# Local attention: which engine writes the masks into the score banks

### What is the reference?

```python
sim = jnp.einsum('bhnqd,bhnkd->bhnqk', bq, bk) * DIM_HEAD ** (-0.5)
sim = jnp.where(allow[None, None], sim, NEG)
attn = jax.nn.softmax(sim, axis=-1)
out = jnp.einsum('bhnqk,bhnkd->bhnqd', attn, bv)
```

### Which lines change?

The mask products stay for unit 0. For every other unit TensorE waits on a new semaphore, and ScalarE copies `windowf` from SBUF into both score banks right after the two exponentials of the unit before, ahead of its evictions `b_mixed` and `b_valued`.

```diff
             def b_scores(u):
                 if u > 0:
-                    pe.wait_ge(exp_in, 2 * u)
-                for h, odd in ((0, 0), (1, 1), (0, 1), (1, 0)):
-                    rows = slice(DH * h, DH * (h + 1))
-                    pe.matmul(ps[W * odd:W * (odd + 1), 4 + h, :], identb[rows, rows],
-                              (windowb if odd == h else windowx)[rows, :], start=True, stop=True)
+                    pe.wait_ge(mask_in, 2 * u)
+                else:
+                    for h, odd in ((0, 0), (1, 1), (0, 1), (1, 0)):
+                        rows = slice(DH * h, DH * (h + 1))
+                        pe.matmul(ps[W * odd:W * (odd + 1), 4 + h, :], identb[rows, rows],
+                                  (windowb if odd == h else windowx)[rows, :], start=True, stop=True)
...
+            def b_masks(u):
+                for h in range(2):
+                    act.wait_ge(exp_in, 2 * u + h + 1)
+                    act.activation(ps[:, 4 + h, :], windowf[:], ACT.Copy).then_inc(mask_in, 1)
...
                 b_exp(u, 0)
                 b_exp(u, 1)
+                if u + 1 < NU:
+                    b_masks(u)
                 if u > 0:
                     b_mixed(u - 1)
```

More of the change, by code:

```diff
@@ L364, in build @@
         norm_in = sem("norm_in")
+        mask_in = sem("mask_in")
         pT_out = sem("pT_out")
```

### What does the profiler show before the change?

The page is one execution under the profiler, slowest core; times in us unless marked ns, Lnnn a source line. Parts: engine busy times, 40 slices in busy tenths (PEclk is TensorE's granted clock), DMA queues, the critical chain, the costliest instruction groups (busy, mean ns, idle before and its releaser), DMA issues.

```text
span 723.5 us, 16674 instructions
## 1 busy us (share of the span) xinstructions
PE 682.9 (94%) x5792; PEld 546.4 (76%) x5792; DVE 484.8 (67%) x1041; ACT 406.2 (56%) x1488; POOL 258.2 (36%) x382
## 2 busy tenths in 40 slices
PE   4899999999999989999999999999899999999895
PEld 3677888887887666777777877788688788788674
DVE  6533333338888578877777777667778778877663
ACT  3354444442222466577667767767666766756751
POOL 2130000000000479767676767313545344333110
PEclk9999999999999999999999999999899999999999
DMA  8802000000000232233333333312656455545432
GB/s 252 323 1 65 1 0 0 0 0 0 0 0 1 59 90 60 78 90 78 95 83 86 83 84 86 86 38 74 194 175 197 154 171 168 159 143 166 132 108 67
DMA packets 66617, 65.97 MB, mean 91 GB/s; under 512 B 12368, under 2 KB 52400, under 8 KB 65904
## 3 DMA queue, kind: packets, MB, share of 16 engines
q1 hardware_dynamic: 60320, 45.90, 23.1%
q0 software_dynamic: 6224, 19.14, 7.5%
HBM read 29.50 MB, written 18.61 MB: 66 GB/s over the span
## 4 chain that ended last, share of the span: by engine, by line
PE 59%; POOL 10%; issue 9%; POOLq 8%; DVE 6%; ACT 4%; SPq 1%; DMA 1%; DVEq 1%; ACTq 0%
PE ps L833 10%; PE ps L845 9%; PE ps L1160 7%; PE ps L1094 6%; POOLq L649 6%; PE ps L1144 6%; PE ps L1135 6%; PE ps L820 4%; PE ps L814 4%; POOL early L641 3%; POOL stage L667 3%; ACT stage L1388 2%; POOLq L651 2%; POOL stage L648 2%; POOL early L660 2%
## 5 line engine op out<-in xcount | busy, mean ns | idle before, releaser
L1456 ACT ACTIVATE early<-ps,nmC 128x128 f32<-128x128 f32 (+1 forms) x224 | 77.7, 360 | 57.0 <-DVE nmC L1853 55.0
L641 POOL TENSOR_TENSOR early<-stage 128x512 f32<-128x512 f32 x64 | 86.5, 1373 | 54.9 <-DVE stage L1745 39.8
L1388 ACT ACTIVATE stage<-ps,nmB 128x128 f32<-128x128 f32 x256 | 90.2, 381 | 19.7 <-DVE nmB L1778 18.7
L845 PE MATMUL ps<-stage 128*128 128x128 f32 (+2 forms) x448 | 86.1, 321 | 1.2 <-DVE stage L1639 1.2
L833 PE MATMUL ps<-stage,early 128*128 128x128 f32 (+2 forms) x448 | 87.0, 323 | 0.0
L833 PEld LDWEIGHTS ps<-stage,early 128*128 128x128 f32 x448 | 65.9, 193 | 24.5 <-issue 15.5
L845 PEld LDWEIGHTS ps<-stage 128*128 128x128 f32 x448 | 65.5, 191 | 12.1 <-issue 1.9
L1634 DVE COPY stage<-ps 128x512 f32<-128x512 f32 x32 | 22.1, 692 | 70.5 <-PE ps L820 70.1
L1333 ACT ACTIVATE stage<-ps 128x512 f32<-128x512 f32 x64 | 31.4, 491 | 65.2 <-PE ps L833 65.2
L1395 ACT ACTIVATE stage<-ps 128x512 f32<-128x512 f32 x64 | 35.3, 595 | 49.7 <-PE ps L1004 49.7
L603 POOL COPY gscr<-early 128x128 f32 (+1 forms) x8 | 2.4, 295 | 169.3 <-PE ps L814 169.2
(11 more groups left out here) (217 smaller groups left out, 1492.2 us busy)
## 6 DMA issues: line engine op xcount, KB each, us to landing
early<-early SPq DMA_DIRECT2D x256, 64.0 KB, 2.0
early<-prows SPq DMA_DIRECT2D x128, 64.0 KB, 2.1
prows<-stage POOLq DMA_DIRECT2D x24, 256.0 KB, 2.6
prows<-early POOLq DMA_DIRECT2D x24, 256.0 KB, 2.6
cos<-prows SPq DMA_DIRECT2D x64, 64.0 KB, 2.3
krows<-stage POOLq DMA_DIRECT2D x8, 320.0 KB, 2.7
stage<-krows SPq DMA_DIRECT2D x32, 80.0 KB, 2.4
x<-in_x SPq DMA_DIRECT2D x4, 256.0 KB, 3.8
```

The lines of the kernel that those rows point to most:

```text
L641: pool.tensor_tensor(to, a, b, (ALU.subtract, ALU.add)[f]).then_inc(rot_in, 1)
L845: t = pe.matmul(ps[:, b, q0:q1], vN[:, b % 2, m, :], simA[:, b % 2, s, at:at + q1 - q0], start=False, stop=False, skip_group_check=True)
L1388: t = act.activation(pB[:, u % 2, at, :], ps[:, 4 + h, i * P:(i + 1) * P], ACT.Exp, bias=nmB[:, u % 2, at:at + 1], accum_out=rsB[:, u % 2, ...
L1456: act.activation(pC[:, n % 2, hg, 0:m], ps[:, 5 + k, hg * P:hg * P + m], ACT.Exp, bias=nmC[:, k, hg:hg + 1], accum_out=rsC[:, k, hg:hg + 1])
```

### How long did it take before?

| | |
|---|---|
| time, median of three | 720.5 us |
| span of the profiled execution | 723.5 us |
| local attention, first to last mask product | 251.6 to 472.8 us |
| TensorE busy, whole span | 682.9 us, 94% |
| VectorE busy | 484.8 us, 67% |
| ScalarE busy | 406.2 us, 56% |
| GpSimd busy | 258.2 us, 36% |
| TensorE's granted clock, 210 to 390 us | 1.00 |

### Faster or slower?

The edit cost 0.53% of the run time.

The changed kernel took 725.89 us (median of 17 runs, 722.97 to 729.95), beside 722.14 us (718.32 to 724.64) for the kernel before in as many runs. The ratio is 1.0053, 95% interval 1.0036 to 1.0070: slower by 0.53%, 3.8 us. Two runs of the kernel before beside the last two experiments, at granted clocks of 0.75 and 0.90, took 874.5 and 760.3 us and are left out of every ratio and median.

A forecast was written before the change was run, and what follows sets the result against it. The prediction took the loop of exponentials, scores, turned probabilities and next exponentials as close to setting the period in the local-attention units. Later scores, 0.25 us x 31 = 7.8 us, gave 728 us, between 716 and 739.

The forecast's parts named there:

- the cause named: ScalarE's two added copies per unit, 1.08 us, stand between last exponential and next scores, and ahead of two evictions.
- TensorE waits for the exponentials, so its products aren't what fills the units: Ahead of the mask products in the local-attention units, TensorE sat idle 22.1 us in 25 units, waiting for ScalarE's exponentials.
- bounded at 7.4 us in the forecast: Removing four 64x512 mask products from TensorE in 31 units saves at most 0.24 us each, 7.4 us.
- The scores begin 0.25 to 0.85 us later: Scores start 0.25 us later in the unit printed, 0.85 us later in the 25 units where TensorE was already waiting.
- A net 0.25 us for each of 31 units: Most local-attention units lose about 0.25 us, full ones little; taken as 0.25 us x 31 = 7.8 us.
- ScalarE's mean wait for the maxima, 0.6 us: Cushion of the next exponentials on ScalarE before a delay holds them up: 18.7 / 31 = 0.6 us per unit.
- The rival, TensorE giving back its time, 713 us: Cushions absorb the later scores, TensorE fills the period and returns 0.24 us per unit; faster by over 0.5% had chance 0.17.
- More jitter with three engines at 7 us: With VectorE, ScalarE and TensorE all at about 7 us per unit, any jitter costs more; no separate size given.

The follow-up runs named there:

- the last two experiments: Not listed outright; apparently those beside 15 runs of the kernel before: no masks, unread copies behind evictions (0.9995), and changed kernel, mask copies behind evictions (1.0276).

### Why the forecast of a small loss was right, and what in it failed

The forecast was 728 us, 7.8 us slower; measured were 725.89 us beside 722.14, a ratio of 1.0053 (1.0036 to 1.0070), 3.8 us. The direction held, and so did the cause named, copies that hold up what the next exponentials need; the size is half, and the reading of TensorE behind it was wrong for most units.

**The main cause.** In the traces ScalarE runs its instructions in the order of the program, and the two mask copies (median 640 ns each, together 1.18 us) stand between the last exponential and everything that the turned probabilities need: the next scores, which wait for the masks, and the eviction of the values. Two kernels show it. With no masks, and copies of the same size that nobody waits for in the change's place, the kernel took 1.0047 of the time before (1.0019 to 1.0075), beside 1.0053 for the change. With the same copies behind the two evictions it took 0.9995 (0.9975 to 1.0016). What costs is not ScalarE's 1.2 us per unit but that they are ahead of the evictions. The two intervals miss each other by only 0.0003, so the place of the copies is shown as a cause, and that it is all of the 3.8 us is not. And TensorE's freed time was worth little here: with no masks written by any engine the ratio was 0.9986 (0.9963 to 1.0010), about 1 us.

**TensorE waits for the exponentials, so its products aren't what fills the units.** Wrong for most units. Of the 22.1 us in 25 waits that the forecast took for idle time of TensorE, 17.2 us in 17 waits are idle time of its weight loads alone, and only 4.9 us in 8 waits stand before products. In the unit that the forecast used, the weight loads stood idle, but the products of the projection before ran from 316.48 to 318.36 us and the mask products started at 318.29. Of the 28 units with a projection ahead of the masks, 22 have the masks 1.81 us behind its first product, as in the units where TensorE is full at 7.02 us; 6 have them 0.44 to 1.72 us later, waiting for the exponentials. After the change the scores start 0.05 us behind the end of the copies in most units, and with a projection ahead that is up to 0.2 us after TensorE was free: the wait for the copies took what the products' 0.24 us gave back. Still, taking the products away altogether, bounded at 7.4 us in the forecast, brought about 1 us, because other loops are close behind: the fastest units before are at 6.78 us, set by the way through VectorE, and GpSimd's adds stretch others up to 8.2 us.

**The scores begin 0.25 to 0.85 us later.** Right in size where nothing else holds them: the wait from the last exponential to the scores went from 0.46 to 1.23 us where TensorE has nothing else to do, 0.77 us later. But it isn't the only way by which the copies cost. The forecast named the held-up evictions and then priced the scores alone. The two ways end together at the transposes: with the scores freed of the copies the transposes waited 1.15 us for the values' eviction. As they run side by side and end at the same time, pricing one of them gave the right delay; but it hid that relieving the scores alone would have saved nothing.

**A net 0.25 us for each of 31 units: this is the step that failed.** It measured 3.8 / 31 = 0.12 us. The forecast set the delay of 0.85 us against ScalarE's mean wait for the maxima, 0.6 us, as if each unit had that mean. But the 18.7 us of that wait lie in 17 places, 4.3 us of them in one, and what a delay costs depends on what sets the period in that unit. In two of the last three intervals nothing else sets it: 5.84 became 6.67 us, 0.83 each and 1.7 in all; the very last gained 0.2. In the others the lengthened loop of 6.67 us is just under VectorE's 6.78 us, and under the 7.02 us that TensorE's work took; there the loss should be small or none, and in the profiled executions, one of each kernel, it was none: the 28 intervals ahead of the last three took 202.1 us before and 201.0 after. So a loss of 0.25 us in most units isn't seen, and that the sum came out on the right side, at twice the size, is in part luck. With GpSimd's adds cut short, the 20 units in a row that took 7.02 us took 6.98 on the mean after the change: a gain of 0.04 us where TensorE was full, instead of the products' 0.24.

**The rival, TensorE giving back its time, 713 us.** It didn't come, not even with the masks left out. Its premise, that TensorE fills the period, held for a run of units at 7.02 us; in the others VectorE's way or GpSimd's adds set the length, and after the change the wait for the copies. What the freed time is worth with GpSimd's adds out of the way as well was not tried.

**More jitter with three engines at 7 us.** Not shown. The normalizations' time beyond 0.69 us added up to 10.7 us before and 9.3 us after, in one execution each. VectorE's normalization stands behind GpSimd's add: 0.69 us free, 0.96 with adds that started 0.97 us before it. The Trainium skill states the rule on the page SBUF — State Buffer, section Who interferes with whom: a VectorE instruction with two SBUF inputs contends with a GpSimd instruction that reads SBUF, the ports they share are an exclusive lock, and issue order decides which of the two is blocked. The trace agrees, with those numbers. With the adds cut to a quarter the kernel before took 0.9953 (0.9930 to 0.9977) and the changed one 0.9979 (0.9953 to 1.0004) of the time before: the change doesn't become a gain, and in the profiled executions of these two the changed kernel still needs 1.4 us more from its first exponential to the last unit's, so the collisions aren't all of why it loses. That the distance shrank from 0.53% to 0.26% may be theirs or noise.

**What stays open.** Of the 3.8 us, 1.5 are seen in the last three intervals, in the kernels as they are and with the adds cut. Where the rest lies isn't settled: the stretch from the first scores to the last is 221.14 us before and 221.45 us after in the profiled executions, while single runs of one kernel differ by 6 us.

A part of the rest may go with TensorE's granted clock, here the mean of a run as a share of full speed. Its mean was 0.990 over the 17 runs of the changed kernel and 0.994 over 35 runs of the kernel before, and in both kernels the runs with the lower clock are the slower ones (changed: 722.97 us at 0.999, 729.95 at 0.987; before: 717.76 at 0.999, 724.65 at 0.986). Straight lines through both sets stand 2.6 us apart at a clock of 0.992, an estimate, which would leave about 1.2 us to the clock; whether the change lowers the clock or chip and chance did isn't shown. The comparison of the copies ahead of the evictions and behind them isn't touched by it, with mean clocks of 0.993 and 0.994.

Nor was it tried what the scores' wait costs by itself with the evictions undelayed and the copies early; with both kinds of work in ScalarE's one order both can't be had. With the mask copies behind the evictions, so that the scores wait still longer, the kernel took 739.79 us, ratio 1.0276 (1.0247 to 1.0305), each unit 7.65 us: against the change, whose scores and evictions end together, the loop grew from 6.67 us by 1.0 and the units from about 7.06 by 0.6, so the change left it some 0.4 us of room.

### What carries over to other kernels?

Before work is moved to an engine with idle time, ask where in its order it will stand, not how much room it has: two copies of one size cost 0.5% ahead of two evictions and nothing that shows behind them, and 2.8% behind them once the next scores had to wait. List every way from the moved work to the next shared step, and price the longest. A cushion taken as a mean over units misleads; find for each kind of unit which loop sets its length, and look at the first and last units, where the engines that usually hide a delay have nothing to do. Before an engine is called waiting, look whether its products stood still or only its weight loads. Work removed from an engine is worth no more than the distance to the loop behind it: TensorE's units of 7.02 us stood 0.24 us above VectorE's 6.78.

### What did the runs show of the hardware that was not expected?

- ScalarE's copy of 128x512 f32 from SBUF into PSUM took 640 ns, as long as its evictions of that size from PSUM into SBUF (604 to 645 ns on the mean), and the copies into bf16 tiles in SBUF 668 ns. The Trainium skill, page ScalarE: Activation LUTs, section Step-by-step: what each stage is for, calls ScalarE's way to PSUM the faster one than its way to SBUF. The 28 ns between the two kinds of copy agree in direction, though the types differ; against the evictions no gain is seen.
- A VectorE product of two SBUF tiles that started 0.03 us behind a GpSimd add took 1.79 us instead of 0.69, 1.1 us more; two such adds take 2.50 us when nothing is in their way. With the adds on 128 columns all 64 normalizations took 691 to 729 ns.
